# Graph attention over 8192 x 8192: steps spread evenly over the turn, ten blocks by ScalarE, shift diagonals by GpSimd

## The diff under test

`LAG` becomes 6, and it is subtracted outside the maximum, so that a wide turn has two steps in every chunk, across the seam of two groups as well. Before, the first chunk of a wide turn had four steps and the second none. Wide groups have ten steps in `ON_ACT` in place of nine, the narrow first group 14 in place of 15, at new places. `make_diagonals` moves from ScalarE (scaled copy) to GpSimd (product with a column), ahead of the next group's first chunk. GpSimd's wait for `row_step` in `make_code` goes, and the places of its finishing pieces move.

```diff
-    LAG = 4
+    LAG = 6
...
-    ON_ACT = {8: tuple(range(5, 54, 6)), 4: tuple(range(5, 64, 4))}
+    ON_ACT = {8: (7, 13, 19, 23, 29, 35, 39, 45, 51, 55), 4: tuple(range(7, 60, 4))}
...
-            return 0 if g == 0 else NJ * (g - 1) + max(0, (q + 1 - first_chunk[g]) * NJ // (NC * SIZES[g]) - LAG)
+            return 0 if g == 0 else max(0, NJ * (g - 1) + (q + 1 - first_chunk[g]) * NJ // (NC * SIZES[g]) - LAG)
...
-                if q == first_chunk[g] + 1:
-                    pool.wait_ge(row_step, ROW_STEPS * g)
...
+            def make_diagonals(g):
+                pool.wait_ge(row_step, ROW_STEPS * (g + 1))
+                if g > 1:
+                    pool.wait_ge(masked, NJ * (g - 1))
+                for k in range(SIZES[g]):
+                    last = pool.tensor_scalar(shifts[:, g % 2, k, :], ident[:, :], row_shift[:, k:k + 1], None, ALU.mult)
+                last.then_inc(shifts_ready, 1)
...
-            PLACES = {4: 0, 8: 1, 12: 2, 16: 3, 20: 4, 28: 5, 36: 6, 40: 7, 44: 8, 48: 9, 52: 10}
+            PLACES = {6: 0, 10: 1, 14: 2, 18: 3, 22: 4, 26: 5, 38: 6, 42: 7, 46: 8, 50: 9, 54: 10}
...
             for q in range(first_chunk[1], NQ):
+                if q in first_chunk:
+                    make_diagonals(chunks[q][0] - 1)
...
+            make_diagonals(NG - 1)
             for s in range(steps_by(NQ - 1), NS):
...
-            def make_diagonals(g):
-                act.wait_ge(row_step, ROW_STEPS * (g + 1))
-                if g > 1:
-                    act.wait_ge(masked, NJ * (g - 1))
-                for k in range(SIZES[g]):
-                    last = nc.scalar.activation(shifts[:, g % 2, k, :], ident[:, :], ACT.Copy,
-                                                scale=row_shift[:, k:k + 1])
-                last.then_inc(shifts_ready, 1)
...
-                if q + 1 in first_chunk and chunks[q][0] in (0, NG - 2, NG - 1):
-                    make_diagonals(chunks[q][0])
-                if q in first_chunk[2:NG - 1]:
-                    make_diagonals(chunks[q][0] - 1)
```

## The program it belongs to

```python
h = maximum(layernorm(x), 0.0)
Wh, We = h @ W, entity @ W
scores = (Wh @ a[:64, 0])[:, None] + (We @ a[64:, 0])[None, :]
e = where(scores > 0, scores, 0.2 * scores)
e = where(adj > 0, e, -9e15)
attention = softmax(e, axis=1)
out = x + elu(attention @ entity + h)
```

## The kernel as it stood

| | before |
|---|---|
| median of 3 runs | 1315.18 us |
| the profiled execution's own time | 1317.39 us |
| its span | 1315.6 us |
| TensorE (PE) busy | 1105.0 us, 84% |
| VectorE (DVE) busy | 1210.1 us, 92% |
| ScalarE (ACT) busy | 1080.5 us, 82% |
| GpSimd (POOL) busy | 347.9 us, 26% |
| DMA busy, slices 5 to 35 | about 60% |

### One profiled run, no edit

One profiled execution on the slowest core, in us unless ns is written; L12 is line 12 of the kernel. 1 busy time (PEld: TensorE's weight loads), 2 busy tenths in 40 slices (PEclk: granted clock), 3 DMA queues, 4 the chain that ended last, 5 costly groups with the idle time before them and its releaser, 6 DMA issues.

```text
span 1315.6 us, 21620 instructions
## 1 busy us (share of the span) xinstructions
PE 1105.0 (84%) x8683; PEld 455.4 (35%) x8683; DVE 1210.1 (92%) x1162; ACT 1080.5 (82%) x1108; POOL 347.9 (26%) x244
## 2 busy tenths in 40 slices
PE   2517777999899997999899997989899998888897
PEld 1512222433334332433334332433333333333342
DVE  6899998999999999999999999999999998999674
ACT  5858897888888988888888988888888988787575
POOL 0011111112011211222021211222011213889587
PEclk9757888999999999999999999999999999999899
DMA  9589886766566665666576665766566664330000
GB/s 255 224 320 347 306 309 227 254 224 238 206 241 224 242 249 196 239 234 227 215 255 225 234 248 208 248 231 228 206 243 237 223 249 154 129 129 12 5 2 16
DMA packets 55028, 278.24 MB, mean 211 GB/s; under 512 B 21136, under 2 KB 21136, under 8 KB 22160
## 3 DMA queue, kind: packets, MB, share of 16 engines
q1 hardware_dynamic: 53616, 272.66, 58.5%
q0 software_dynamic: 1312, 4.20, 1.0%
HBM read 274.74 MB, written 2.10 MB: 210 GB/s over the span
## 4 chain that ended last, share of the span: by engine, by line
PE 36%; DVE 26%; ACT 19%; issue 16%; POOL 1%; DMA 1%; DVEq 0%; SPq 0%; ACTq 0%; POOLq 0%
PE acc L927 17%; DVE dump L719 14%; DVE weights L765 10%; ACT weights L504 8%; PE masked_ps L908 8%; PE dens L962 7%; ACT codes L490 6%; ACT shifts L548 1%; ACT weights L500 1%; PE aux L980 1%; PE dens L943 1%; PE masked_ps L891 1%; PE aux L875 1%; ACT codes L458 1%; DMA adj_buf<-in_adj 1%
## 5 line engine op out<-in xcount | busy, mean ns | idle before, releaser
L765 DVE SCALAR_TENSOR_TENSOR weights<-u_rows,v_cols,masked_ps 128x1024 f32<-128x1024 f32 (+1 forms) x507 | 569.9, 1156 | 66.0 <-PE masked_ps L908 58.8
L719 DVE CUSTOM_DVE_ANT_0 dump<-s_rows,codes 128x2048 uint8<-128x2048 bf16 x256 | 618.7, 2417 | 8.8 <-ACT codes L490 5.0
L504 ACT ACTIVATE weights<-weights,s_cols 128x1024 f32<-128x1024 f32 (+1 forms) x507 | 519.2, 1048 | 119.2 <-DVE weights L765 114.6
L927 PE MATMUL acc<-weights,ent 128*64 128x512 f32 x2048 | 516.6, 621 | 62.8 <-ACT weights L504 61.5
L490 ACT ACTIVATE codes<-adj_buf 128x2048 fp8e4<-128x2048 int32 x200 | 378.3, 1897 | 10.2 <-DMA adj_buf<-in_adj 10.1
L908 PE MATMUL masked_ps<-shifts,codes 128*128 128x128 bf16 x4096 | 297.3, 222 | 86.8 <-DVE weights L765 26.9
L908 PEld LDWEIGHTS masked_ps<-shifts,codes 128*128 128x128 fp8e4 x4096 | 236.3, 99 | 356.1 <-DVE weights L765 153.7
L962 PE MATMUL dens<-weights,ones 128*32 128x512 f32 x1664 | 224.2, 611 | 0.0
L346 POOL TENSOR_SCALAR codes<-adj_buf 128x2048 uint8<-128x2048 int32 x56 | 107.9, 1927 | 397.0 <-DVE chunk_max L719 208.5
L927 PEld LDWEIGHTS acc<-weights,ent 128*64 128x64 f32 x2048 | 123.4, 138 | 255.2 <-issue 146.7
L361 POOL TENSOR_TENSOR codes<-weights 128x1024 f32<-128x1024 f32 (+1 forms) x64 | 140.9, 2213 | 69.7 <-ACT weights L504 69.4
(11 more groups left out here) (105 smaller groups left out, 345.8 us busy)
## 6 DMA issues: line engine op xcount, KB each, us to landing
adj_buf<-in_adj SPq DMA_DIRECT2D x256, 1024.0 KB, 4.8
ent<-in_L_gnn_entity_embs SPq DMA_DIRECT2D x4, 512.0 KB, 6.8
codes<-in_x SPq DMA_DIRECT2D x4, 512.0 KB, 9.5
x_tile<-in_x POOLq DMA_DIRECT2D x7, 256.0 KB, 5.2
out<-h_tile POOLq DMA_DIRECT2D x7, 256.0 KB, 4.8
x_tile<-in_x POOLq DMA_DIRECT2D x2, 128.0 KB, 5.0
out<-h_tile POOLq DMA_DIRECT2D x2, 128.0 KB, 4.2
a_sb<-in_L_gnn_a SPq DMA_DIRECT2D x2, 0.2 KB, 2.3
```

The costliest lines, as they stand in the source:

```text
L504: nc.scalar.activation(weights[:, n, cols], weights[:, n, cols], ACT.Exp, bias=s2_cols[:, j:j + 1]).then_inc(weights_ready, 1)
L719: dve.tensor_tensor_reduce(out=dump[:, :], in0=s2_rows[:, c * CH:(c + 1) * CH], in1=codes[:, code_slot(g, c), k, :].bitcast(U8), scale=1.0 ...
L765: dve.scalar_tensor_tensor(out=weights[:, n, cols], in0=u_rows[:, g % 2, 0:w], scalar=v_cols[:, j:j + 1], in1=mask_slot(s), op0=ALU.max, o ...
L927: last = pe.matmul(acc[odd * F:(odd + 1) * F, w], ent[:, j + odd, 0:F], weights[:, n, cols.start + w.start:cols.start + w.stop], start=(j ...
```

## On the chip

Run time stayed within half a per cent, down by 0.19%.

The changed kernel takes 1312.76 us (median of 20 runs, 1308.88 to 1314.19) against 1314.84 us of the kernel before (20 runs). The ratio is 0.9981, 95% interval 0.9974 to 0.9987: 2 us, or 0.19%, faster.

What follows compares the result with a forecast made beforehand. VectorE was taken to set the pace in the long middle, idle there only in waits for mask products. 1315.2 us - 6.8 (tenth block) + 2.6 (its waits) - 3 (smoother loop) = 1308 us, range 1299 to 1317.

Steps and rivals of the forecast that it cites:

- the diagonals on GpSimd: At the turn between groups: moving them off ScalarE frees engines with slack; GpSimd is otherwise idle, they are wanted several chunks later.
- The eight products: GpSimd's eight small operations for the diagonals: 2 to 3 us, from 0.57 us for a 128x512 operation with two scalars.
- the tenth block by ScalarE: Six wide turns: 1.24 us each off VectorE, 7.4 us; 6.8 after the narrow turn's return; 2.6 us back as waits.
- Spreading the steps: Wide turns, together with moving the diagonals: mostly fewer VectorE waits for mask products, 0.5 us net per turn, 3 us over six.
- The two more steps behind the last chunk: End of the kernel: they only move from one side of the last chunk to the other; no term in the sum.
- the forecast's sign: Whole kernel: faster; chance of over 0.3% faster 0.65, within 0.3% 0.25, slower 0.1.

## Looking back

### Why the prediction had the direction right and the size wrong

The forecast was 1308 us, 6.8 us faster, from 1299 to 1317 us; measured were 1312.8 us, 2 us faster. The range holds the time, the gain does not bear out the forecast. Below, a wide turn is the time in which a group of eight row tiles is worked through, from one seam between groups to the next, and an undisturbed one is one without the 1 to 1.6 us of extra waits for TensorE that some of these turns have.

**Main cause.** What the change saved on VectorE was given back at the seams between groups, because GpSimd made the diagonals ahead of its next code chunk, for which VectorE soon waits. In the profiles VectorE's busy time fell by 16.1 us (1210.1 to 1194.0), and its waits for GpSimd's codes rose from 1.8 to 17.2 us: 4.1 us at the first seam, 4.6 at the second, 1.7 at each of the five wide ones behind them. With GpSimd first waiting for the row shift, then making its code chunk and only then the diagonals, the same work took 1302.8 us (ratio to the kernel before 0.9913 in place of 0.9981), and an undisturbed wide turn 144.7 us in place of 146.4. With the diagonals back on ScalarE and the rest of the change kept it took 1309.0 us (ratio 0.9956), nearly the forecast: as it was ordered, the move to GpSimd cost 3 us of the 4.7 us that are missing, where the forecast had it cost nothing.

**The step that failed: the diagonals on GpSimd were put at no cost, since it is otherwise idle and they are wanted several chunks later.** It was true that nobody waits for the diagonals in the wide turns, and that GpSimd was idle beforehand. What was left out is what stands behind them in GpSimd's own order: the code chunk that VectorE needs 7.2 us after the row shift (637.2 to 644.4 us). The eight products were put at 2 to 3 us; they took 6.6 us. A product alone took 0.60 us, no less for 128 columns than the operation that was scaled down takes for 512: that one takes 0.61 us, and the mean of 0.57 us mixed in two of 256 columns at 0.40. One of the eight took 2.55 us beside a chunk maximum of VectorE. The Trainium skill, "SBUF — State Buffer", section "Who interferes with whom", says that a VectorE instruction with two SBUF inputs and a GpSimd instruction that reads SBUF contend for a shared pair of ports, and that the one issued first holds it while the other is blocked. This case agrees both ways: here the maximum began 0.20 us ahead of the product and ran its 2.28 us, and the product was stretched. With the code chunk ahead of the diagonals but without a wait for the row shift, GpSimd began about 10 ns before VectorE's small row maximum, and that took 1.89 us in place of 0.23, so 1309.4 us was all that was reached. A wait for the row shift ahead of the chunk, as the kernel before had it, keeps these two apart.

**Mis-sized: the tenth block by ScalarE, put at 1.24 us off VectorE in each of six wide turns with 0.4 us given back as waits.** Removing it from the changed kernel left an undisturbed wide turn at 146.35 us, against 146.4 with it, and made the whole kernel about 1.4 us slower by the ratios, whose intervals overlap. The forecast had 7.4 less 2.6, so 4.8 us, for it. VectorE waits 4.8 us for mask products with nine blocks and 5.9 us with ten: the block brings 1.1 us of waits. The new list alone, on the old steps, made the kernel 3 us slower (1318.99 us), mostly since in the narrow first turn the chunk maxima began sooner after GpSimd's code chunks and took 82.7 us in place of 78.8. The prediction had no term for that.

**Spreading the steps, put at 3 us over six turns: the size held for the turn, not the mechanism.** With the spread alone, the wide turn was 0.8 us shorter, more than the 0.5 us put down. But the gain was forecast as fewer waits for mask products, and these stayed at 5.6 us. And the kernel as a whole took 1316.46 us (ratio 1.0009, interval 0.9996 to 1.0022). Part of what it lost is the same 4 us of blocked maxima in the first turn.

**The two more steps behind the last chunk, said only to move from one side of it to the other.** The stretch behind the last chunk grew from 93.6 to 97.1 us, 3.5 us. Two wide steps cost VectorE 2.5 us of it; and the row maximum at its start took 1.99 us in place of 0.22, beside a pair sum of GpSimd. Two narrow steps fewer in the first turn and two wide ones exchanged for narrow ones in the second save 2.5 us of VectorE. As a sum the step nearly held, and it is not the main cause.

**What made the forecast's sign right.** An undisturbed wide turn went from 147.6 to 146.4 us, close to the 1.3 us per turn that the forecast had, and that is luck, since it came by other terms. VectorE's busy time fell by 3.0 us in it, 1.2 for the step less and 1.8 for chunk maxima that no longer collide with GpSimd (74.9 to 73.1 us), which the forecast did not have; and 1.7 us of waits for codes, which it did not have either, came on top. By parts, the spread alone gave 0.8 us, the ten blocks on top of it 0.2 us, and GpSimd's diagonals 0.2 us. The last is small because two equal things were exchanged: with the diagonals on ScalarE VectorE waits 7.8 us for masks in the turn, with them on GpSimd 5.9 us and the 1.71 us at the seam. Over the whole kernel, with an undisturbed turn for each of the five full wide ones, the traces add up to 5 x -1.2 us there, -1.5 in the turn ahead of them and -0.2 in the one behind, then +1.9 in the first turn (108.8 to 110.6 us), where the first seam lies, and +3.5 behind the last chunk: -2.3 us, against 2.1 us measured. Why ScalarE's diagonals bring those waits, the longest 31 us behind the seam, was not followed up, nor how each part moves the maxima against GpSimd's work.

### What to carry to other kernels

When work moves to an idle engine, look at what is next in that engine's own order and when its consumer will need it, not only at when the moved work is needed; put the piece with the nearer deadline first. Two engines whose instructions hold each other up also need to be kept apart in time: a wait that looks redundant for the data may be what keeps a long instruction of one from starting beside a short one of the other. A block moved off the bottleneck is worth what its waits leave of it, and that is measured by removing one block from the kernel as it is, since parts measured alone (here the spread +0.1%, the new blocks +0.2%, together -0.4%) need not add up.

### What the runs showed of the hardware

- GpSimd's product of 128x128 float32 with a column into bf16 takes 0.60 us; its float32 operation with two constants takes 0.61 us for 128x512 and 0.40 us for 128x256, and a 128x2048 int32 chunk into bytes takes 1.89 us. So the product is dear for its size; which of its column operand and its bf16 output makes it so, if either, is not shown.
- An instruction of VectorE on eight columns with two inputs in SBUF took 1.89 us in place of 0.23 when GpSimd's chunk had begun about 10 ns earlier; in the kernel before, one chunk maximum of 2.28 us took 6.17 us beside GpSimd's pair sums. The exponent step, which has one of its two wide inputs in PSUM, was not slowed: in the profile after it took 1.28 us on 1,024 columns in the 26 steps beside GpSimd's products, as in the 155 with GpSimd idle.
- Going the other way, a GpSimd product of 0.60 us took 2.55 us beside a chunk maximum.
